# Which engine issues the small copies of the second head group's keys, and in what order SyncE issues two weight loads

## The chip, the cores and the metric

The kernel runs on the 8 cores of one Trainium2 chip; each core computes one of the 8 batch entries, and no core sends anything to another. A core has TensorE (PE in the profile), VectorE (DVE), ScalarE (ACT), GpSimd (POOL) and SyncE (SP). SyncE and ScalarE both issue DMAs, each on a queue of its own; a DMA that ScalarE issues stands in ScalarE's own stream of instructions ("ACTq" in the timeline). The metric is the device time in microseconds (us) of the slowest core.

## The reference, cut to what matters

Four layers run one after the other for each batch entry of 512 tokens by 512 features. The change lies in the attention part of the second.

```
x = _L0_cond_ref(x, theta, phi)                       # rotation of groups of four features
scale, shift = split(silu(_sin_emb(timestep)) @ W_ada + b_ada)
x = _ln(src) * (1.0 + scale) + shift
q = (x @ Wq + bq) ; k = (x @ Wk + bk) ; v = (x @ Wv + bv)      # 16 heads of 32
scores = einsum('bhqd,bhkd->bhqk', q / sqrt(32), k) + attention_bias   # bias: 16 x 512 x 512 floats per core
scores = where(src_mask, -inf, scores)
ctx = einsum('bhqk,bhkd->bhqd', softmax(scores), v)
x = x + (ctx @ Wo + bo)
h = _ln(x) * g2 + beta2
x = x + _gelu2(h @ W1 + b1) @ W2 + b2                 # W1: 512 x 2048, read in four quarters
x = _L2_cond_ref(x, ...)                              # adapter with one of 16 experts
x = _L3_cond_ref(x, ...)                              # finite differences on the 512 x 512 grid
```

## The kernel before, in words

**Units.** Attention is cut into 64 units `u`: 4 groups of 4 heads, in each group 4 tiles of 128 query tokens (a step `s` is one group and one tile, so 16 steps), in each step 4 heads. The loops over `t` on TensorE, VectorE and ScalarE all run over slots; in slot `t` TensorE computes the scores of unit `t` (L852), turns the probabilities of unit `t-3` (L865) and, every fourth slot, forms the context of a step (L881). VectorE adds the bias and finds the maximum (L556). ScalarE takes the turned probabilities of unit `t-3` out of PSUM (L708, three heads of four), then forms the exponentials of unit `t` (L699). There are two PSUM banks for turned probabilities, so TensorE can turn unit `u` only when unit `u-2` was taken out.

**Stacks.** Queries and keys are split into a high and a low part. For a score product in one pass of 96 rows instead of three of 32, they are stacked: for each head, three DMAs of 64 KB (L365, in `stack`) copy rows from the parts to `q_stack` or `k_stack`, SBUF to SBUF. One side of one group is 4 heads, so 12 DMAs. There are two stack buffers, group modulo 2. Units 0 to 7 are computed without stacks (`UNSTACKED`); unit 8 is the first that waits for both stacks of group 0, unit 16 the first that waits for both stacks of group 1, unit 32 for those of group 2.

**Who issues them.** SyncE issues the queries of groups 0 and 1 after its five bias loads, and later the queries and keys of groups 2 and 3 (`STACK_AT`). ScalarE issues the keys of groups 0 and 1, one head in each of slots 0 to 7, behind the exponentials of that slot. Also on ScalarE, behind the copies of slots 6, 10, 14 and so on, stands the load of the bias of a later step (1 MB, L323).

**Weights.** The first quarter of W1 (1 MB, L391, read by VectorE from slot 14 on) and Wo (1 MB, L405), the expert ids, the experts (1 MB) and two rows (0.5 MB) follow on SyncE behind those 24 query copies.

The order on every engine is written out by hand, by slot numbers. The program prints the functions next.

Of the kernel before, what the change touches and what calls it, by code (L numbers as in the profile page):

```python
# [29 lines left out]
GH = P // DH  # L30
# [58 lines left out]
SLOTS = 5  # L89
# [24 lines left out]
def slot_taken(g, which):  # L114

    return slot_project(g, which)[-1] + 1
# [13 lines left out]


W1_ON_POOL = (0, QUARTERS - 1)
W1_AT, W1_LOADED = (14, 30, 43, 53), (SLOTS - 1, 8, 11, 14)
W1_FIRST_REST = 23

ON_POOL = range(3, UNITS, 2)
# [10 lines left out]
def by_rows(array):  # L147
    return array.rearrange("(p t) d -> p t d", t=T)
# [62 lines left out]
def attention(nc, a, shared, h):  # L211


    with ExitStack() as ctx:
# [43 lines left out]
        def q_parts(g):  # L258
            return later_q if g else first_q

        def k_parts(g):
            return later_k if g else first_k
# [44 lines left out]
        STACKS = 16 * 3 * GH  # L307
        FIRST, SECOND = range(GH // 2), range(GH // 2, GH)

        STACK_AT = {SLOTS - 1: [(g, 0, heads) for g in range(2) for heads in (FIRST, SECOND)]}  # L310
        for n in range(2, GROUPS):
            for after, which, heads in zip((3, 4, 5, 6), (0, 0, 1, 1), (FIRST, SECOND) * 2):
                STACK_AT.setdefault((n - 1) * T + after, []).append((n, which, heads))
        bias_tiles = a["fside_Bx16xSxS_0"].rearrange("h (p t) k -> h t p k", t=T)
# [3 lines left out]
        def load_ada(engine, i):  # L318
            engine.dma_start(w_ada[:, i, :], a["L1_cond_W_ada"][i * P:(i + 1) * P]).then_inc(ada_in[i], 16)

        def load_bias(engine, s):
            g, t, slot = s // T, s % T, s % SLOTS
            engine.dma_start(probs[:, slot * GH:(slot + 1) * GH, :],  # L323
                             bias_tiles[g * GH:(g + 1) * GH, t].rearrange("h p k -> p h k")).then_inc(bias_landed[slot], 16)
# [30 lines left out]
        def stack(engine, g, which, heads):  # L355

            parts, out, order = ((q_parts(g), q_stack, (0, 0, 1)), (k_parts(g), k_stack, (0, 1, 0)))[which]
            job = (job_q, job_k)[which](g)
            engine.wait_ge(job_taken, job + 1)
            if g >= 2:  # L360

                engine.wait_ge(scores_ready, (g - 1) * T * GH)
            for head in heads:
                for row, part in enumerate(order):
                    engine.dma_start(out[g % 2][row * DH:(row + 1) * DH, head, :].bitcast(F32),  # L365
                                     parts[part][head * DH:(head + 1) * DH, :].bitcast(F32)).then_inc(stacked[g % 2][which], 16)

        with nc.Block() as block:  # L368
            @block.sync
            def _(sp):  # L370
                sp.dma_start(shared.columns[:, :], a["columns"]).then_inc(trig_in, 16)
                for i in range(2):
                    sp.dma_start(x1[:, i * HX:(i + 1) * HX, :], by_rows(a["x"])[:, i * HX:(i + 1) * HX, :]).then_inc(x_in[i], 16)
                load_ada(sp, 0)
                sp.dma_start(ada_row[:, :], a["L1_cond_b_ada"].rearrange("(o n) -> o n", o=1)).then_inc(row_in, 16)

                def by_tiles(name):
                    return a[name].rearrange("(t p) n -> p t n", p=P)

                load_ada(sp, 2)  # L380
                sp.wait_ge(ada_in[1], 16)
                sp.dma_start(mask_in[:, :, :], by_rows(a["mask"])).then_inc(mask_landed, 16)
                sp.dma_start(raw_k, by_tiles("L1_cond_Wk")).then_inc(raw_in[1], 16)
                sp.dma_start(raw_q, by_tiles("L1_cond_Wq")).then_inc(raw_in[0], 16)
                sp.dma_start(raw_v, by_tiles("L1_cond_Wv")).then_inc(raw_in[2], 16)

                def load_w1(q):

                    if q:
                        sp.wait_ge(shared.w1_split, DT * q)  # L390
                    sp.dma_start(raw[:, :, :], a["L1_cond_W1"][:, q * D:(q + 1) * D].rearrange("(t p) n -> p t n", p=P)).then_inc(shared.w1_in, 16)  # L391

                for s in range(STEPS):
                    if s < SLOTS:
                        load_bias(sp, s)
                    else:
                        sp.wait_ge(probs_turned, GH * (s - SLOTS) + GH)
                    if s == 0:
                        sp.dma_start(rows[:, ROW_BV:ROW_BO + 1, :], a["attention_rows"][ROW_BV:ROW_BO + 1].partition_broadcast(P)).then_inc(rows_in, 16)
                    for group, which, heads in STACK_AT.get(s, []):  # L400
                        stack(sp, group, which, heads)
                    if s in W1_LOADED:
                        load_w1(W1_LOADED.index(s))
                    if s == SLOTS - 1:
                        sp.dma_start(wo[:, :, :], by_tiles("L1_cond_Wo")).then_inc(wo_in, 16)  # L405
                        sp.dma_start(shared.ids[:, :], a["expert_ids"].partition_broadcast(P)).then_inc(shared.expert_in, 16)
                        sp.dma_start(shared.experts[:, :, :], a["experts_t"]).then_inc(shared.expert_in, 16)
                        sp.dma_start(rows[:, ROW_G2:ROW_BETA2 + 1, :], a["attention_rows"][ROW_G2:ROW_BETA2 + 1].partition_broadcast(P)).then_inc(norm_rows_in, 16)

                sp.wait_ge(shared.w1_split, DT * QUARTERS)  # L410
                sp.dma_start(raw[:, :, :], a["L1_cond_W2"][0:D].rearrange("(t p) n -> p t n", p=P)).then_inc(shared.w2_in[0], 16)
# [263 lines left out]
            def _(act):  # L675
# [80 lines left out]
                for t in range(UNITS + TAKE):  # L756
                    for g in range(1, GROUPS):
                        if t == slot_taken(g, 0):
                            round_q(g)
                        if t == slot_taken(g, 1):  # L760
                            round_k(g)
                    if 0 <= t - TAKE < UNITS and (t - TAKE) % GH not in DVE_HEADS:
                        take_turned(t - TAKE)
                    if t < UNITS:
                        exponent(t)
                    if t < 2 * GH:
                        stack(act, t // GH, 1, [t % GH])
                    if t >= TAKE and (t - TAKE) % GH == GH - 1 and (t - TAKE) // GH + SLOTS < STEPS:
                        act.wait_ge(probs_turned, t - TAKE + 1)
                        load_bias(act, (t - TAKE) // GH + SLOTS)  # L770
                    if t >= CONTEXT and (t - CONTEXT) % GH == 0:
                        copy_recip((t - CONTEXT) // GH)
# [822 lines left out]
```

## Time and profile before

| | us |
|---|---|
| runs | 306.24, 307.4, 334.81 (median 307.4) |
| profiled execution | 306.14 |
| its span on the slowest core (core 6) | 304.4 |
| spans of the eight cores | 295.6 to 304.4 |

| engine | busy us | share of the span |
|---|---|---|
| PE | 282.7 | 93% |
| DVE | 216.8 | 71% |
| ACT | 148.5 | 49% |
| POOL | 100.1 | 33% |

The span runs from the first to the last instruction of the slowest core; the profiled execution's own time is 1.74 us longer. PE is busy in nearly the whole span. In the stretch that the change touches, about 40 to 80 us from the span's start, the first group's scores are computed, the values are projected, and the last projections of group 1 and the first of group 2 run beside them.

### The profile page before, as it was taken

Reading aid. Unit: us, or ns where it says so; the run is one execution under the profiler, and the core shown is the slowest. Engines: PE = TensorE matmul, PEld = TensorE weight load, DVE = VectorE, ACT = ScalarE, POOL = GpSimd, SP = SyncE. Lnnn points to the kernel's source line nnn. Section 1 sums busy time; section 2 is a strip of 40 time slices with the busy share of each in tenths; the row PEclk is TensorE's granted clock in tenths of the full one; section 3 lists DMA queues with packets and bytes.
Section 4 is the critical chain, followed back from the end, with each engine's and each line's share of the span. In section 5 each row is a group of like instructions: output and inputs, shape, how many; then the busy total and the mean of one; then the engine's idle time right before and its main releaser. Section 6 shows DMA issues by size and latency. Waiting matters only on the chain. (4 is left out here: it accounts for less than half of the span.)

```text
span 304.4 us, 5303 instructions; the slowest of 8 cores (295.6 to 304.4 us)
## 1 busy us (share of the span) xinstructions
PE 282.7 (93%) x1941; PEld 210.9 (69%) x1941; DVE 216.8 (71%) x464; ACT 148.5 (49%) x297; POOL 100.1 (33%) x96
## 2 busy tenths in 40 slices
PE   7899999989998989887998999999999999998873
PEld 7737877757775766554766799888888878876431
DVE  3196633464886797699688872888874979696993
ACT  4753632247777858655678353656660312122113
POOL 1036499200593360236050220000000334527470
PEclk9979999999999999999899999999999999999989
DMA  6999997699799966986103003874408000010103
GB/s 145 310 345 263 308 301 188 180 298 325 234 281 281 250 194 172 306 233 203 75 5 136 2 0 90 260 277 138 138 2 310 0 0 16 22 36 1 36 0 138
DMA packets 25563, 49.45 MB, mean 162 GB/s; under 512 B 2857, under 2 KB 3381, under 8 KB 25410
## 3 DMA queue, kind: packets, MB, share of 16 engines
q1 hardware_dynamic: 18290, 34.96, 37.7%
q10 hardware_dynamic: 7248, 14.16, 16.2%
q8 instruction: 15, 0.25, 0.4%
q14 instruction: 10, 0.08, 0.1%
HBM read 41.74 MB, written 1.05 MB: 141 GB/s over the span
## 5 line engine op out<-in xcount | busy, mean ns | idle before, releaser
L556 DVE CUSTOM_DVE_ANT_0 at_probs<-shared,at_probs 128x512 f32<-128x512 f32 x64 | 43.7, 686 | 29.2 <-PE shared L857 21.7
L699 ACT ACTIVATE at_probs<-at_probs,at_neg_max 128x512 f32<-128x512 f32 x64 | 46.3, 724 | 28.3 <-DVE at_neg_max L556 27.4
L432 POOL TENSOR_TENSOR at_probs<-at_probs,at_masked_add 128x512 f32<-128x512 f32 x31 | 36.9, 1216 | 55.7 <-DMA at_probs<-in_fside_Bx16xSxS 55.7
L1462 PE MATMUL ff_acc<-weights,ff_act_hi 128*128 128x512 f32 x128 | 42.2, 411 | 0.0
L1004 PE MATMUL shared<-h_hi,weights 128*128 128x512 f32 (+1 forms) x152 | 41.0, 356 | 0.3 <-PEq L368 0.3
L865 PE MATMUL at_ps_p<-padded,at_probs 128*128 128x128 f32 x256 | 39.1, 275 | 2.3 <-ACT at_probs_t L708 2.3
L865 PEld LDWEIGHTS at_ps_p<-padded,at_probs 128*128 128x128 f32 x256 | 31.9, 142 | 11.8 <-issue 5.4
L708 ACT COPY at_probs_t<-at_ps_p 128x512 f32<-128x512 f32 x48 | 27.8, 579 | 19.1 <-PE at_ps_p L865 18.9
L852 PE MATMUL shared<-at_k_stack,at_q_stack 96*128 96x512 f32 x56 | 29.9, 533 | 1.7 <-issue 1.5
L1004 PEld LDWEIGHTS shared<-h_hi,weights 128*128 128x128 f32 x152 | 26.9, 188 | 4.6 <-issue 0.5
L1462 PEld LDWEIGHTS ff_acc<-weights,ff_act_hi 128*128 128x128 f32 x128 | 23.4, 188 | 6.2 <-issue 1.4
L1004 PE MATMUL shared<-h_lo,weights 128*128 128x512 f32 (+1 forms) x76 | 27.0, 356 | 0.0
L1151 POOL TENSOR_TENSOR x<-x,ff_rows 128x512 f32<-128x512 f32 x4 | 6.1, 1536 | 60.2 <-PE ff_ps_t L1423 60.2
L1462 PE MATMUL ff_acc<-weights,ff_act_lo 128*128 128x512 f32 x64 | 25.3, 395 | 0.0
L813 PE MATMUL at_ps_m<-weights 128*128 128x512 f32 x84 | 24.5, 413 | 0.0
L1373 ACT ACTIVATE ff_act<-shared,columns 128x512 f32<-128x512 f32 x16 | 11.0, 690 | 19.8 <-PE shared L1004 19.7
L923 PE MATMUL at_ps_x<-padded 128*128 128x128 f32 x126 | 17.7, 305 | 1.6 <-POOL eps L418 1.6
L1226 DVE TENSOR_TENSOR ff_act_lo<-ff_act,ff_act_hi 128x512 fp32r<-128x512 f32 x16 | 11.0, 690 | 10.8 <-ACT ff_act_hi L1373 10.6
L923 PEld LDWEIGHTS at_ps_x<-padded 128*128 128x128 f32 x126 | 17.2, 220 | 2.1 <-POOL eps L418 1.6
L813 PE MATMUL at_ps_m<-at_wo,at_ctx_t 128*128 128x512 f32 x28 | 15.5, 638 | 2.9 <-DVE x L605 2.7
L881 PE MATMUL at_ps_x<-at_probs_t,at_v_sb 128*32 128x128 f32 x512 | 17.3, 276 | 0.0
L813 PEld LDWEIGHTS at_ps_m<-weights 128*128 128x128 f32 x84 | 14.4, 189 | 2.8 <-issue 0.8
(219 smaller groups left out, 529.3 us busy)
## 6 DMA issues: line engine op xcount, KB each, us to landing
at_probs<-in_fside_Bx16xSxS ACTq DMA_DIRECT2D x11, 1024.0 KB, 8.1
raw<-in_L_cond_W SPq DMA_DIRECT2D x6, 1024.0 KB, 6.2
at_probs<-in_fside_Bx16xSxS SPq DMA_DIRECT2D x5, 1024.0 KB, 19.3
ff_raw<-in_L_cond_W SPq DMA_DIRECT2D x2, 1024.0 KB, 6.2
at_q_stack<-at_q_hi SPq DMA_DIRECT2D x24, 64.0 KB, 4.5
at_w_ada<-in_L_cond_W_ada ACTq DMA_DIRECT2D x2, 512.0 KB, 8.0
x<-in_x SPq DMA_DIRECT2D x2, 512.0 KB, 8.9
at_w_ada<-in_L_cond_W_ada SPq DMA_DIRECT2D x2, 512.0 KB, 12.0
```

Source lines behind the costliest of these rows:

```text
L432: g_.tensor_tensor(tile, tile, masked_add[:, s % T, :], ALU.add).then_inc(bias_masked, 1)
L556: v.tensor_tensor_reduce(tile, ps_s[u % SCORE_BANKS][:, :], tile, -1.0, 3.0e38, ALU.add, ALU.min, neg_max[s % 2][:, head:head + 1]).then_i ...
L699: nc.scalar.activation(tile, tile, ACT.Exp, scale=-1.0, bias=neg_max[s % 2][:, head:head + 1], accum_out=sums[s % 2][:, head:head + 1]).th ...
L708: nc.scalar.copy(probs_t[s % 2][:, head, :, :].rearrange("p t k -> p (t k)"), ps_p[u % 2][:, :]).then_inc(turned_taken[u % 2], 1)
L813: product = nc.tensor.matmul(job_bank(n)[:, :], lhs, rhs, start=(k == 0), stop=(k == len(products) - 1))
L852: product = nc.tensor.matmul(ps_s[u % SCORE_BANKS][:, :], lhs, rhs, start=(k == 0), stop=u in ON_POOL and k == len(products) - 1)
L865: last = nc.tensor.transpose(ps_p[u % 2][:, t * P:(t + 1) * P], probs[:, u % RING, t * P:(t + 1) * P], ident[:, :])
L881: last = nc.tensor.matmul(ps_ctx[s % 2][head * DH:(head + 1) * DH, :], v_sb[:, t, col:col + DH], probs_t[s % 2][:, head, t, :], start=(t = ...
L923: nc.tensor.matmul(ps_ctx[0], ident[:, :], ident[:, :], start=True, stop=True)
L1004: last = nc.tensor.matmul(shared.banks[i % SCORE_BANKS][:, tokens], lhs, rhs, start=(k == 0 and tokens.start == 0), stop=(k == len(pairs) ...
L1226: v.tensor_tensor(acts[1][:, i, :], act32[:, i % 2, :], acts[0][:, i, :].bitcast(F32), ALU.subtract).then_inc(act_split, 1)
L1462: last = nc.tensor.matmul(acc[n % 2][:, :], lhs, rhs, start=(i == 0 and k == 0), stop=(i == FT - 1 and k == 2))
```

## The change

ScalarE issues the key copies of group 0 only (`if t < GH`). The 12 key copies of group 1 go to SyncE. There the order behind the fifth bias load becomes: queries of group 0, first quarter of W1, queries of group 1, Wo, keys of group 1, ids, experts, rows. Number, size and content of all DMAs stay as they were.

```
-W1_AT, W1_LOADED = (14, 30, 43, 53), (SLOTS - 1, 8, 11, 14)
+W1_AT, W1_LOADED = (14, 30, 43, 53), (8, 11, 14)
...
-        STACK_AT = {SLOTS - 1: [(g, 0, heads) for g in range(2) for heads in (FIRST, SECOND)]}
+        STACK_AT = {}
...
                     if s in W1_LOADED:
-                        load_w1(W1_LOADED.index(s))
+                        load_w1(W1_LOADED.index(s) + 1)
                     if s == SLOTS - 1:
+                        stack(sp, 0, 0, range(GH))
+                        load_w1(0)
+                        stack(sp, 1, 0, range(GH))
                         sp.dma_start(wo[:, :, :], by_tiles("L1_cond_Wo")).then_inc(wo_in, 16)
+                        stack(sp, 1, 1, range(GH))
                         sp.dma_start(shared.ids[:, :], a["expert_ids"].partition_broadcast(P)).then_inc(shared.expert_in, 16)
...
-                    if t < 2 * GH:
-                        stack(act, t // GH, 1, [t % GH])
+                    if t < GH:
+                        stack(act, 0, 1, [t])
```

ScalarE's stream in slots 5 to 7, before:

```order
L708 COPY at_probs_t<-at_ps_p 128x512
L699 ACTIVATE at_probs,at_sums<-at_probs,at_neg_max 128x512
L365 DMA at_k_stack<-at_k_hi 32x512
L365 DMA at_k_stack<-at_k_lo 32x512
L365 DMA at_k_stack<-at_k_hi 32x512
L323 DMA at_probs<-in_fside_Bx16xSxS 128x4x512
L708 COPY at_probs_t<-at_ps_p 128x512
L699 ACTIVATE at_probs,at_sums<-at_probs,at_neg_max 128x512
```

and in the changed kernel, where the lines of this part are numbered 4 higher:

```order
L712 COPY at_probs_t<-at_ps_p 128x512
L703 ACTIVATE at_probs,at_sums<-at_probs,at_neg_max 128x512
L323 DMA at_probs<-in_fside_Bx16xSxS 128x4x512
L712 COPY at_probs_t<-at_ps_p 128x512
L703 ACTIVATE at_probs,at_sums<-at_probs,at_neg_max 128x512 x2
```

The three copies of slot 6 (and those of slots 4, 5 and 7, which have the same form) no longer stand between the exponentials and the next copy out of PSUM; the bias load stays.

SyncE's stream, where the load of W1's first quarter stood and stands, before:

```order
L365 DMA at_q_stack<-at_q_hi 32x512 x2
L365 DMA at_q_stack<-at_q_lo 32x512
L391 DMA raw<-in_L_cond_W 128x4x512
L405 DMA at_wo<-in_L_cond_Wo 128x4x512
L406 DMA ids<-in_expert_ids 128x16
L407 DMA experts<-in_experts_t 128x2048
```

and in the changed kernel, from the last query copy of group 1 on:

```order
L365 DMA at_q_stack<-at_q_lo 32x512
L408 DMA at_wo<-in_L_cond_Wo 128x4x512
L365 DMA at_k_stack<-at_k_hi 32x512
L365 DMA at_k_stack<-at_k_lo 32x512
L365 DMA at_k_stack<-at_k_hi 32x512 x2
L365 DMA at_k_stack<-at_k_lo 32x512
L365 DMA at_k_stack<-at_k_hi 32x512 x2
L365 DMA at_k_stack<-at_k_lo 32x512
L365 DMA at_k_stack<-at_k_hi 32x512 x2
L365 DMA at_k_stack<-at_k_lo 32x512
L365 DMA at_k_stack<-at_k_hi 32x512
L410 DMA ids<-in_expert_ids 128x16
```

W1's first quarter has moved 12 copies forward, between the queries of group 0 and of group 1; 12 key copies now stand between Wo and the ids.

## Rows read from the trace of the kernel before

**Rows 1.** The page, slowest core: span, then busy time of each engine.
```profile
span 304.4 us, 5303 instructions; the slowest of 8 cores (295.6 to 304.4 us)
...
PE 282.7 (93%) x1941; PEld 210.9 (69%) x1941; DVE 216.8 (71%) x464; ACT 148.5 (49%) x297; POOL 100.1 (33%) x96
```

**Rows 2.** Span and mean granted TensorE clock of three cores.
```profile
core 3: 303.9 us, clock 0.980
core 4: 295.6 us, clock 0.995
...
core 6: 304.4 us, clock 0.983
```

**Rows 3.** Waits of PE, core 6: us in total, times, longest.
```profile
PE at_ps_p L865 <- ACT at_probs_t L708: 2.3, 3, 1.1
...
PE shared L852 <- issue: 1.5, 1, 1.5
```

**Rows 4.** Timeline of PE, core 6: start, us, instruction, [idle before <-releaser].
```profile
65.55 0.66 PE L865 MATMUL at_ps_p<-padded,at_probs 128*128 128x128 f32 x4
65.96 0.48 PE L852 MATMUL shared<-at_k_stack,at_q_stack 96*128 96x512 f32 x1
...
66.86 0.48 PE L852 MATMUL shared<-at_k_stack,at_q_stack 96*128 96x512 f32 x1
68.49 0.63 PE L865 MATMUL at_ps_p<-padded,at_probs 128*128 128x128 f32 x4 [1.14 <-ACT at_probs_t L708]
...
79.33 0.47 PE L852 MATMUL shared<-at_k_stack,at_q_stack 96*128 96x512 f32 x1
...
107.51 0.47 PE L852 MATMUL shared<-at_k_stack,at_q_stack 96*128 96x512 f32 x1 [1.53 <-issue]
```

**Rows 5.** Timeline of ACT, core 6, slots 6 and 7.
```profile
65.64 0.72 ACT L699 ACTIVATE at_probs<-at_probs,at_neg_max 128x512 f32<-128x512 f32 x1
...
66.42 0.61 ACTq L365 DMA_DIRECT2D at_k_stack<-at_k_hi  x1
67.08 0.64 ACTq L323 DMA_DIRECT2D at_probs<-in_fside_Bx16xSxS  x1
67.76 0.58 ACT L708 COPY at_probs_t<-at_ps_p 128x512 f32<-128x512 f32 x1 [1.31 <-PE at_ps_p L865]
```

**Rows 6.** Line L365, core 6: ns of one issue (min/median/max), first and last start.
```profile
L365 SPq DMA_DIRECT2D at_q_stack<-at_q_hi x24: 507/594/1710, 47.7 to 119.8; - x24
...
L365 ACTq DMA_DIRECT2D at_k_stack<-at_k_hi x8: 514/587/617, 59.2 to 69.1; - x8
```

**Rows 7.** Timeline of SyncE's queue, core 6: start, us, DMA.
```profile
47.75 1.34 SPq L365 DMA_DIRECT2D at_q_stack<-at_q_hi  x2
...
55.64 0.59 SPq L391 DMA_DIRECT2D raw<-in_L_cond_W  x1
...
79.16 1.15 SPq L365 DMA_DIRECT2D at_q_stack<-at_q_hi  x2
...
91.62 0.51 SPq L365 DMA_DIRECT2D at_k_stack<-at_k_hi  x1
...
102.79 0.51 SPq L365 DMA_DIRECT2D at_k_stack<-at_k_hi  x1
```

**Rows 8.** DMA issues, core 6, 50 to 54 us: KB, median us to landing.
```profile
at_k_stack<-at_first_k_hi ACTq DMA_DIRECT2D x2, 64.0 KB, 2.0
```

**Rows 9.** The same, last key copy of group 1: core 6, then core 3.
```profile
at_k_stack<-at_k_hi ACTq DMA_DIRECT2D x1, 64.0 KB, 10.2
...
at_k_stack<-at_k_hi ACTq DMA_DIRECT2D x1, 64.0 KB, 11.9
```

**Rows 10.** Last issue of group 1's keys and first stacked product, core 3.
```profile
70.04 0.60 ACTq L365 DMA_DIRECT2D at_k_stack<-at_k_hi  x1
...
82.05 0.47 PE L852 MATMUL shared<-at_k_stack,at_q_stack 96*128 96x512 f32 x1 [1.55 <-issue]
```

**Rows 11.** The same product on core 5, timeline of PE.
```profile
80.11 0.47 PE L852 MATMUL shared<-at_k_stack,at_q_stack 96*128 96x512 f32 x1 [0.76 <-issue]
```

**Rows 12.** Busy us by engine in a stretch, core 6, then clock, DMA share, GB/s.
```profile
40.00:60.00 20.00, 20.00 (x86) 14.01 (x85) 7.58 (x17) 5.94 (x13) 15.29 (x14) 1.00 0.77 207
60.00:70.00 10.00, 8.86 (x76) 5.96 (x79) 4.93 (x15) 4.16 (x10) 0.00 (x0) 1.00 1.02 309
```

## The prediction

> **What bounds the kernel now.** I read the page first. TensorE is busy 282.7 us of a span of 304.4, VectorE 71% and ScalarE 49% [rows 1]. So a microsecond counts only where it takes idle time from TensorE, and ScalarE matters only at the places where TensorE waits for it. Then the cores: spans go from 295.6 to 304.4 us, and with them goes the mean granted clock (1.0 is 2.4 GHz), 0.995 on core 4 against 0.983 and 0.980 on cores 6 and 3 [rows 2]. The time is that of the slowest core, so the reader should see that 8.8 us between cores that do the same work is far more than any term below.
>
> Then TensorE's waits. On core 6 it waited three times for the copy out of PSUM on ScalarE, 2.3 us in all, 1.1 the longest, and once 1.5 us for something that the view calls issue [rows 3]. The timeline places them. The longest of the first kind stands at 68.49 us: 1.14 us idle before unit 6 is turned, released by ScalarE's copy [rows 4]. The 1.5 stands at 107.51, at the first product of group 2, which waits for stacks to land.
>
> What held the copy that ended at about 68.3? It is the copy of unit 4, whose turning started on TensorE at 65.55 and took 0.66, so its input was there at 66.21 [rows 4]. The copy started at 67.76 [rows 5]. In between ScalarE ran the exponentials of slot 6 from 65.64 to 66.36, and its sequencer issued three key copies, the last from 66.42 to 67.03, and the bias load from 67.08 to 67.72, before it came to the copy. One issue of a key copy takes ScalarE 0.59 us in the median [rows 6]. ScalarE was thus busy with issuing, which the page doesn't count as busy.
>
> The second place is the landing of the same keys. On core 6 the last of them was issued at 69.1 (the last start in [rows 6]) and landed 10.2 us later [rows 9], at 79.3; unit 16, the first that needs them, ran at 79.33 [rows 4]. There the landing is just in time. On core 3 the last was issued at 70.04, took 11.9 us [rows 9], landed at 81.94, and TensorE started unit 16 at 82.05 after 1.55 us idle [rows 10]. Core 5 lost 0.76 us at the same product [rows 11]. So issuing these keys from ScalarE costs twice: in ScalarE's stream, and at unit 16.
>
> **The change part by part.**
>
> ScalarE, removed: 12 key copies, 12 x 0.59 = 7.1 us of issuing [rows 6]. Most of it lies in times when ScalarE would wait for TensorE or VectorE anyway; what is on the path is the 1.14 us. Without the three copies of slot 6 the bias load is issued in the place of the first of them and is over 3 x 0.6 = 1.8 us earlier, at 65.9; then the copy of unit 4 waits only for the end of the exponentials, 65.64 + 0.72 = 66.36, and starts at about 66.4 instead of 67.76. TensorE followed the start of that copy by 68.49 - 67.76 = 0.73 us, so it would be free to turn unit 6 at 67.1. Its product before that ends at 66.86 + 0.48 = 67.34 [rows 4]. The whole 1.14 us goes, and nothing new stands there: minus 1.14 us.
>
> Unit 16, core 6: TensorE arrives 1.14 us earlier, at about 78.2, which the old landing at 79.3 would have taken back entirely. This is where the other half of the change decides. SyncE now issues from 47.75, where the first query copy of group 1 stood, W1's first quarter (0.59, with the gap 0.63), then 12 query copies. In the trace these 12 took from 47.75 to the load of W1 at 55.64 [rows 7], 7.9 us or 0.66 each, so they end at 56.3; Wo to 56.9; 12 key copies at 0.66 to 64.8. Their last start is thus about 64.2 against 69.1, 4.9 us earlier. Landing 10.2 us later as now gives 74.4, 3.8 us ahead of 78.2; with core 3's 11.9 it is 76.1, still ahead. With 2.0 us, the landing of a key copy between 50 and 54 us [rows 8], it is 66.2. Which holds doesn't change the sum. Cost on core 6: nothing, and the cover is 2.1 to 12 us wide. On cores 3 and 5 another 1.55 and 0.76 us go, but neither is the core that sets this execution's end, and core 3 would then be at 303.9 - 2.6 = 301.3.
>
> W1's first quarter is read by VectorE from slot 14 and has until 79 us; it moves from 55.64 to 47.75, into a stretch where the DMA engines were 0.77 busy, and out of the stretch from 60 to 70 in which they were full at 1.02 [rows 12]. It is early either way: no term. Wo is issued at 56.3 as before. Ids, experts and rows are issued about 8 us later, done by about 67.5; SyncE's next duty is at 79.16 [rows 7], 1.14 us earlier now, so it has 10 us to spare.
>
> What could get worse is group 0's keys. ScalarE issues them from 43 to 56.5 us, and in place of an empty queue they now find W1 beside them. Unit 8 needs them at 65.96 [rows 4]. Bounds from the rows: a landing of 2.0 us [rows 8] puts the last at 58.5, one of 11.9 [rows 9] at 68.4. I take the nearer: the load beside them is one of 1 MB, then Wo, while the 11.9 was measured behind four loads and a bias load. Cost 0; at the far bound 2.4 us.
>
> Behind 80 us nearly everything is tied to TensorE's progress by waits, the copies of group 2 too, so their wait at 107.51 should stay about as long, and the gain is carried to the end.
>
> **Sum.** 306.14 - 1.14 = 305.0 us against the profiled execution. That one stands 1.3 us below the median of the runs shown, 307.4, which has one run at 334.81 above it. The two undisturbed runs and the profiled one, 306.24, 307.4 and 306.14, have a mean of 306.6; minus 1.14 and 0.2 for the executions in which a core like core 3 ends last gives 305.3, and that is my number. Note for the chances that 2% is about what a measurement of this kernel can tell from no change, 6.1 us here.
>
> **Rivals.**
>
> A, nothing gained, 306.6. The wait at 107.51 could depend on the DMA engines and not on TensorE, and then it grows by what was won before it. For it: the row names no engine as the releaser [rows 4], as those at unit 16 did not where a landing was late [rows 10, 11]. Against: its copies are issued behind waits on units that TensorE must have turned. The same result comes if the end is set by another core or a lower clock. The Trainium skill (DMA: Bandwidth & Descriptors, "Issuing engines are not separate DMA queues") says that spreading issues over engines saves only the issuing sequencer's time, "which is usually small relative to the DMA itself"; by that the gain would be about none. By that rule's second half, the trace doesn't agree: 0.59 us an issue, three in a row, cost TensorE most of 1.14 us.
>
> B, more gained, 303.5. The end is often set by a core of a lower clock, and such a core arrives at unit 16 behind saturated DMA engines. If the slowest is one like core 3, it wins 1.1 + 1.55 = 2.7 us; with some of the wait at 107.51 relieved too, 3.1. For it: core 3 is only 0.5 us behind core 6 [rows 2]. Against: core 6 was the slowest.
>
> C, slower than before, 309.4. SyncE's queue becomes the late one. Between 48 and 65 us it has 24 copies and two loads to issue, and single issues there reach 1.71 us [rows 6]. When it issued the 12 keys of group 2 beside loads, the first started at 91.62 and the last at 102.79 [rows 7], 1.0 us apiece, some of that a wait. At 1.0 us each the last key copy of group 1 starts at 47.75 + 1.26 + 23 = 72.0 and lands, with 10.2, at 82.2: 4.0 us after 78.2. That takes back the gain and adds 2.9, so 306.6 + 2.9 = 309.5. It decides from 0.8 us an issue on: (78.2 - 10.2 - 49.0) / 23 = 0.83. Against it: with only bias loads behind it SyncE kept 0.66.
>
> D, group 0's keys land late by W1 beside them: at the far bound 2.4 us, less the gain, 307.9.
>
> **Chances.** Forecast 0.50, A 0.22, B 0.17, C 0.06, D 0.05. Only C at issue times near the longest would pass 2% upward, and only a luckier clock on all slow cores would pass it downward. So faster by over 2% 0.03, within 2% 0.94, slower 0.03. The range: from 302.8 (B with the lower of the undisturbed runs, 306.14 - 3.1, and a little) to 308.3 (A and most of D, with the higher undisturbed run, 307.4, and 0.3% more); C and the rest are left out.
>
> **What would show it.** Right: no idle time near 67.3 us ahead of turning unit 6 on any core; ScalarE's copy of unit 4 at about 66.5; key copies of group 1 on SyncE ending near 65 us, and no wait at unit 16 on cores that had one. Wrong: an idle at unit 8 (group 0's keys), an issue time on SyncE above 0.8 us, a wait at unit 16, or at 107 us a wait that has grown by about a microsecond.

## The result and the profile after

The changed kernel takes 305.51 us in the median of 12 runs (304.45 to 319.14); the kernel before, run again beside it, 307.47 (12 runs, 305.98 to 334.81). The ratio is 0.9943, 95% interval 0.9916 to 0.997: faster by 1.7 us, a change of less than 2%. In a second timing, on another occasion, the ratio was 0.9938 (0.9891 to 0.9984). Executions in which the cores of a die run at a lower clock are left out of the ratios, and such cores out of the averages by core below.

The profiled execution took 305.51 us, span 303.7 us. Its page, slowest core (columns as in [rows 1]):

```profile
span 303.7 us, 5303 instructions; the slowest of 8 cores (297.6 to 303.7 us)
...
PE 281.0 (93%) x1941; PEld 211.0 (69%) x1941; DVE 214.4 (71%) x464; ACT 148.6 (49%) x297; POOL 100.8 (33%) x96
```

The cores again, spans and granted clock:

```profile
core 3: 300.7 us, clock 0.989
core 4: 300.4 us, clock 0.986
core 5: 303.7 us, clock 0.980
core 6: 300.9 us, clock 0.985
```

Core 5 is now the slowest. Core 6 went from 304.4 to 300.9 us, core 4 from 295.6 to 300.4. The mean of the eight spans is 300.6 in both profiled executions, so a comparison of two spans tells nothing of 1.7 us here. What can be compared is a stage, on each core: the time from the start of one unit's score product on TensorE to that of another.

The first place of the prediction, on core 5: TensorE from unit 8 on, then unit 16 and unit 32 (timeline, start, us).

```profile
64.22 0.66 PE L869 MATMUL at_ps_p<-padded,at_probs 128*128 128x128 f32 x4
64.63 0.48 PE L856 MATMUL shared<-at_k_stack,at_q_stack 96*128 96x512 f32 x1
...
65.53 0.48 PE L856 MATMUL shared<-at_k_stack,at_q_stack 96*128 96x512 f32 x1
65.85 0.60 PE L869 MATMUL at_ps_p<-padded,at_probs 128*128 128x128 f32 x4
...
76.82 0.47 PE L856 MATMUL shared<-at_k_stack,at_q_stack 96*128 96x512 f32 x1
...
107.10 0.58 PE L856 MATMUL shared<-at_k_stack,at_q_stack 96*128 96x512 f32 x1 [4.80 <-issue]
```

and ScalarE in slots 6 and 7:

```profile
63.44 0.59 ACT L712 COPY at_probs_t<-at_ps_p 128x512 f32<-128x512 f32 x1 [0.35 <-PE at_ps_p L869]
63.74 0.42 ACTq L323 DMA_DIRECT2D at_probs<-in_fside_Bx16xSxS  x1
...
64.91 0.59 ACT L712 COPY at_probs_t<-at_ps_p 128x512 f32<-128x512 f32 x1 [0.17 <-PE at_ps_p L869]
```

The turning of unit 6, which stood behind 1.14 us of idle time [rows 4], now follows its neighbour after 0.32 us without a gap: 65.53, then 65.85. The copy of unit 4 starts at 64.91, when its input (64.22 + 0.66) is there. Against the start of unit 8 it comes 0.28 us later; before, 67.76 - 65.96 = 1.80.

But the last row has 4.80 us of idle time where core 6 had 1.53 and core 5 1.95. The waits at units 16 and 32, and the stages between them, averaged over the cores of each profiled execution (us; a stage is the difference of two starts, a wait the idle time in brackets at that product):

| kernel | cores | unit 8 to 16 | wait at 16 | unit 16 to 32 | wait at 32 | unit 8 to 32 |
|---|---|---|---|---|---|---|
| before | 8 | 13.70 | 0.34 | 27.98 | 1.88 | 41.68 |
| changed | 8 | 12.23 | 0.22 | 28.92 | 2.94 | 41.15 |

Units 8 to 16 became 1.47 us shorter. Units 16 to 32 became 0.94 us longer, and the longer wait at unit 32, 1.06, accounts for it. That wait is for the last key copy of group 2. Counted from the start of unit 16, SyncE issued it after 22.9 us before and after 22.5 now, in the mean of eight cores; it landed 5.0 us after its issue before and 6.4 us after it now (8.2 on core 5, which waited longest). The sums, 27.9 and 28.8, are the two stages within 0.1 us.

The longer wait has a second cost. On core 5 of the changed kernel the granted clock fell in the three us from the start of unit 32; on core 6 before it did not (busy us by engine, then clock, DMA share, GB/s):

```profile
107.10:110.10 3.00, 3.00 (x10) 2.29 (x11) 1.78 (x6) 0.81 (x2) 0.34 (x2) 0.53 0.76 204
```
```profile
107.51:110.51 3.00, 3.00 (x34) 2.38 (x38) 3.00 (x7) 1.46 (x5) 2.22 (x2) 1.00 0.98 335
```

It fell so on six of the eight cores of the changed kernel, and on two of eight before. From unit 32 to unit 48 the eight cores take 30.94 us in the mean; before it was 29.84.

The rest is about the new loads' landing. On SyncE's queue, core 5:

```profile
45.53 0.59 SPq L391 DMA_DIRECT2D raw<-in_L_cond_W  x1
...
54.44 0.57 SPq L408 DMA_DIRECT2D at_wo<-in_L_cond_Wo  x1
...
61.91 0.77 SPq L365 DMA_DIRECT2D at_k_stack<-at_k_hi  x1
...
63.33 0.44 SPq L411 DMA_DIRECT2D experts<-in_experts_t  x1
```

and the landings of W1's quarter, of Wo, and of the last key copy of group 1 (core 5, KB, us from issue to landing):

```profile
raw<-in_L_cond_W SPq DMA_DIRECT2D x1, 1024.0 KB, 15.2
...
at_wo<-in_L_cond_Wo SPq DMA_DIRECT2D x1, 1024.0 KB, 16.1
...
at_k_stack<-at_k_hi SPq DMA_DIRECT2D x1, 64.0 KB, 14.8
```

On the same core before, W1's quarter landed after 7.2 us and Wo after 12.1. Core 5 is one of the worst: over the eight cores W1's quarter landed after 9.4 to 16.6 us (before 5.9 to 8.1), the last key copy of group 1 after 3.1 to 14.8 (before 7.0 to 11.9). SyncE issues as forecast (8.9 us from W1 to Wo), the last key starts 2.7 us ahead of unit 8 where it came 3.1 us behind it [rows 4, 6], but it lands 14.8 us later, at 76.7, and unit 16 runs at 76.82: on this core just in time, where before it was 0.76 us late [rows 11].

### The profile page after: what moved, and what is told of

Read it like the earlier page. It is cut to its first block and busy times, and to the rows that moved or that the text cites. A ratio compares the mean times of both kernels' runs of the same rounds, so it can differ in the third digit from the quotient of the medians.

```text
span 303.7 us, 5303 instructions; the slowest of 8 cores (297.6 to 303.7 us)
## 1 busy us (share of the span) xinstructions
PE 281.0 (93%) x1941; PEld 211.0 (69%) x1941; DVE 214.4 (71%) x464; ACT 148.6 (49%) x297; POOL 100.8 (33%) x96
## 3 DMA queue, kind: packets, MB, share of 16 engines
q10 hardware_dynamic: 6672, 13.37, 15.3%
HBM read 41.74 MB, written 1.05 MB: 141 GB/s over the span
## 5 line engine op out<-in xcount | busy, mean ns | idle before, releaser
L703 ACT ACTIVATE at_probs<-at_probs,at_neg_max 128x512 f32<-128x512 f32 x64 | 46.4, 726 | 27.3 <-DVE at_neg_max L560 27.0
L436 POOL TENSOR_TENSOR at_probs<-at_probs,at_masked_add 128x512 f32<-128x512 f32 x31 | 37.6, 1236 | 59.5 <-DMA at_probs<-in_fside_Bx16xSxS 59.4
L712 ACT COPY at_probs_t<-at_ps_p 128x512 f32<-128x512 f32 x48 | 27.9, 581 | 20.0 <-PE at_ps_p L869 19.7
L856 PE MATMUL shared<-at_k_stack,at_q_stack 96*128 96x512 f32 x56 | 29.8, 532 | 4.8 <-issue 4.8
L817 PE MATMUL at_ps_m<-weights 128*128 128x512 f32 x84 | 25.2, 423 | 0.0
L1377 ACT ACTIVATE ff_act<-shared,columns 128x512 f32<-128x512 f32 x16 | 11.1, 692 | 19.9 <-PE shared L1008 19.7
L927 PE MATMUL at_ps_x<-padded 128*128 128x128 f32 x126 | 16.7, 293 | 1.6 <-POOL eps L422 1.6
L856 PEld LDWEIGHTS shared<-at_k_stack,at_q_stack 96*128 96x128 f32 x56 | 10.7, 191 | 10.4 <-issue 8.5
L927 PEld LDWEIGHTS at_ps_x<-padded 128*128 128x128 f32 x126 | 16.2, 209 | 2.1 <-POOL eps L422 1.6
```

The costliest lines, as they stand in the source:

```text
L436: g_.tensor_tensor(tile, tile, masked_add[:, s % T, :], ALU.add).then_inc(bias_masked, 1)
L703: nc.scalar.activation(tile, tile, ACT.Exp, scale=-1.0, bias=neg_max[s % 2][:, head:head + 1], accum_out=sums[s % 2][:, head:head + 1]).th ...
L712: nc.scalar.copy(probs_t[s % 2][:, head, :, :].rearrange("p t k -> p (t k)"), ps_p[u % 2][:, :]).then_inc(turned_taken[u % 2], 1)
L817: product = nc.tensor.matmul(job_bank(n)[:, :], lhs, rhs, start=(k == 0), stop=(k == len(products) - 1))
L856: product = nc.tensor.matmul(ps_s[u % SCORE_BANKS][:, :], lhs, rhs, start=(k == 0), stop=u in ON_POOL and k == len(products) - 1)
L927: nc.tensor.matmul(ps_ctx[0], ident[:, :], ident[:, :], start=True, stop=True)
```

## The experiments

**Theory 1**: the price was ScalarE's sequencer, which can't start the copy that TensorE waits for while it issues. **Theory 2**, formed when the wait at unit 32 was seen: part of the gain is given back because experts and rows, 1.5 MB issued 8 us later than before, now fill the DMA engines after unit 16, so group 2's keys land later. Rivals stand with each run. In all of them the stages are read as above; this is the whole table. The last column is the ratio to the kernel before, where enough executions could be compared; it rests on 9 executions of the changed kernel, 7 of after_third, 2 of keys_last, 3 of experts_late_keys2_early, 11 of before_cleared and 10 of copies_first. Each stage is read from one execution per row.

| kernel | cores | 8 to 16 | wait 16 | 16 to 32 | wait 32 | 8 to 32 | ratio |
|---|---|---|---|---|---|---|---|
| before | 8 | 13.70 | 0.34 | 27.98 | 1.88 | 41.68 | |
| changed | 8 | 12.23 | 0.22 | 28.92 | 2.94 | 41.15 | 0.9943 |
| after_again | 4 | 12.04 | 0.00 | 28.98 | 3.46 | 41.02 | |
| after_third | 8 | 11.95 | 0.00 | 28.29 | 2.20 | 40.24 | 0.9938 |
| w1_early_only | 4 | 14.21 | 0.80 | 27.82 | 1.92 | 42.03 | |
| issue_cost_only | 2 | 13.32 | 0.00 | 29.20 | 2.72 | 42.52 | |
| keys_moved_only | 8 | 11.95 | 0.00 | 30.32 | 4.45 | 42.27 | |
| keys_last | 6 | 13.69 | 1.61 | 28.65 | 1.94 | 42.34 | 1.0116 |
| experts_late | 8 | 12.26 | 0.28 | 28.11 | 2.09 | 40.37 | |
| group2_keys_early | 8 | 12.59 | 0.56 | 27.51 | 1.49 | 40.10 | |
| experts_late_keys2_early | 8 | 12.07 | 0.09 | 26.63 | 0.82 | 38.70 | 0.9930 |
| before_cleared | 8 | 13.25 | 0.00 | 26.14 | 0.52 | 39.39 | 0.9946 |
| copies_first | 8 | 11.95 | 0.00 | 27.13 | 1.20 | 39.08 | 0.9932 |

**The changed kernel again**, no edit.

> The changed kernel itself, once more, so that its stages can be read from a second execution. Theory 1 (the gain is made between units 8 and 16 and partly given back at unit 32): the stretch from the start of unit 8 to that of unit 16 takes 11.95 to 12.2 us on cores without a wait at unit 16, against 13.3 to 15.0 before; the wait at unit 32 is 2.3 us or more on most cores, against a mean of 1.9 before; the time is 1 to 2.5 us below the kernel before. Rival (the gain is carried whole, and the longer wait at unit 32 in the first profile was chance): the wait at unit 32 is back at 1.1 to 2.8 us with a mean near 1.9.

> The changed kernel a third time, beside the two kernels of this call. Theory 2 (backlog): unit 8 to unit 16 in 11.95 us on cores without a wait at unit 16, wait at unit 32 with a mean of about 3 us; time 0.5 to 2.5 us below the kernel before. Rival: a mean wait at unit 32 near the 1.9 us of before.

Measured: 11.95 or 11.96 us from unit 8 to 16 on 11 of the 12 cores; the wait at unit 32 3.46 and 2.20 us in the mean. Only the first meets the 3 us of theory 2; the second, 2.20, lies between theory and rival. Over the three executions the mean wait, each core once, is (8 x 2.94 + 4 x 3.46 + 8 x 2.20) / 20 = 2.75 against 1.88. It is longer, by 0.3 to 1.6 us from execution to execution. The landing of group 2's last key copy goes with it: 6.4, 6.8 and 5.7 us in the three, 5.0 before. So does the clock: it fell after unit 32 on 13 of these 20 cores, on 2 of 8 before. The 15 cores where it fell took 31.3 us from unit 32 to 48 in the mean, the 13 others 29.8.

**Only the order of the loads.** ScalarE keeps the keys; SyncE issues queries 0, W1, queries 1, Wo.

```
-                    if t < GH:
-                        stack(act, 0, 1, [t])
+                    if t < 2 * GH:
+                        stack(act, t // GH, 1, [t % GH])
...
-                        stack(sp, 1, 1, range(GH))
```

> Only the other half of the change: W1's first quarter between queries 0 and 1 on SyncE; ScalarE still issues the keys of groups 0 and 1 in slots 0 to 7. Theory 1: the idle of 1.1 us ahead of turning unit 6 is back on every core; the keys of group 1 land somewhat earlier than before (under 10.2 us for the last) since less is queued beside them, so the waits at unit 16 shrink from 0.4 to 1.6 us to under 0.5; the time is that of the kernel before less 0 to 0.7 us. Rival (the loads' place is what brings the gain): the time is the changed kernel's, 1.2 us or more below before.

The idle time ahead of unit 6's turning is back, and on core 1 unit 16 waits more, not less (timeline of PE):

```profile
65.21 0.63 PE L868 MATMUL at_ps_p<-padded,at_probs 128*128 128x128 f32 x4 [0.99 <-ACT at_probs_t L711]
77.92 0.47 PE L855 MATMUL shared<-at_k_stack,at_q_stack 96*128 96x512 f32 x1 [1.71 <-issue]
```

Cores 0 and 2, which did not wait at unit 16, take 13.46 and 13.37 us from unit 8 to 16, as before. So the order of the loads brings none of the gain in that stage. The expectation that the waits at unit 16 shrink failed: they were 0, 1.71, 0 and 1.50 us on four cores, mean 0.80 against 0.34. What can be read is four cores of one execution; there is no ratio.

**Only the move of the keys.** SyncE: queries 0, queries 1, keys 1, then W1 and Wo.

```
                         stack(sp, 0, 0, range(GH))
-                        load_w1(0)
                         stack(sp, 1, 0, range(GH))
-                        sp.dma_start(wo[:, :, :], ...
                         stack(sp, 1, 1, range(GH))
+                        load_w1(0)
+                        sp.dma_start(wo[:, :, :], ...
```

> ScalarE issues the keys of group 0 only, as in the change, but SyncE issues queries 0, queries 1, keys 1 and only then W1's first quarter and Wo. Theory 1 (the gain comes from ScalarE's stream, the order of the weight loads is of no account): no idle ahead of turning unit 6, the stretch from unit 8 to unit 16 takes 12.0 us, no wait at unit 16, and the time is the changed kernel's within 0.7 us. Rival (the place of the loads matters): 3.5 MB of loads are issued together from about 64 us, beside the bias loads of steps 5 and 6, so bias or W1 lands late and VectorE or GpSimd holds TensorE up between units 14 and 24; the time is over 1 us longer than the changed kernel's.

Units 8 to 16 take 11.95 us on all eight cores and none waits at unit 16: for that stage the place of the loads is of no account, as theory 1 has it. But then four loads in a row, 3.5 MB from about 62 us on, meet the bias loads, and the wait at unit 32 is 4.45 us, 2.6 above before. From 6 to 30 us behind the start of unit 16 the mean DMA share is 1.01 to 1.06 in every slice of three us, where before it fell to 0.74 and 0.86 in the last two; group 2's last key copy lands after 7.9 us instead of 5.0. Waits of PE on its core 0, 60 to 110 us:

```profile
PE shared L856 <- issue: 4.8, 1, 4.8
PE at_ps_p L869 <- ACT at_probs_t L712: 0.3, 1, 0.3
```

The rival was right that the place matters, wrong on where: not between units 14 and 24, but at unit 32. The stretch from 8 to 32 is 0.6 us longer than before and 1.1 to 2.0 longer than in the changed kernel's first and third execution. This is what putting W1 and Wo between the copies is worth in that stretch; the time itself can't be compared here.

**Only the issuing.** The changed kernel, with 12 DMAs of 16 bytes on ScalarE where the key copies stood.

```
+                    if GH <= t < 2 * GH:
+                        for n in range(3 * (t - GH), 3 * (t - GH) + 3):
+                            act.dma_start(spare[:, 4 * n:4 * n + 4], shared.columns[0:1, 0:4]).then_inc(spare_in, 16)
```

> The changed kernel, but in the place of each of the 12 key copies that it took from ScalarE there stands a DMA of 16 bytes from a constant into a spare tile that nobody reads; the keys themselves are issued by SyncE as in the change. Theory 1 (ScalarE's sequencer time is the price): each such issue takes about 0.6 us as a copy of 64 KB does, the idle of about 1.1 us ahead of turning unit 6 is back, there is no wait at unit 16, and the time is about 1.1 us above the changed kernel's. Rival (the price was the copies' size or their traffic): the issues are much shorter than 0.5 us, the idle stays away, and the time is the changed kernel's.

The 12 issues (ns, min/median/max) and the place on PE, core 2:

```profile
L775 ACTq DMA_DIRECT2D at_spare<-columns x12: 574/592/1143, 56.4 to 66.2; - x12
```
```profile
65.62 0.63 PE L874 MATMUL at_ps_p<-padded,at_probs 128*128 128x128 f32 x4 [1.06 <-ACT at_probs_t L713]
```

An issue of 16 bytes holds ScalarE for 0.592 us, one of 64 KB for 0.587 [rows 6]; the idle time is back at 1.06 us, units 8 to 16 take 13.23 and 13.41 us on the two cores that can be read, and unit 16 does not wait. The price is the issue, not the traffic. That settles theory 1 for this stage; the time itself can't be compared.

**Keys behind the loads.** SyncE: queries 0, W1, queries 1, Wo, ids, experts, rows, keys 1.

```
                         sp.dma_start(wo[:, :, :], ...
-                        stack(sp, 1, 1, range(GH))
                         sp.dma_start(shared.ids[:, :], ...
                         sp.dma_start(shared.experts[:, :, :], ...
                         sp.dma_start(rows[:, ROW_G2:ROW_BETA2 + 1, :], ...
+                        stack(sp, 1, 1, range(GH))
```

> The changed kernel with the 12 key copies of group 1 behind ids, experts and rows on SyncE, not ahead of them: queries 0, W1, queries 1, Wo, ids, experts, rows, keys 1. Theory 2 (what is given back at unit 32 is a backlog in the DMA engines: experts and rows, 1.5 MB, are issued 8 us later than before and fill the engines after unit 16, when they had slack before): with these loads 7.9 us earlier again the DMA share in the six us after unit 16 falls from about 1.0 towards 0.8, and the wait at unit 32 from a mean of 3 us to about 2; the keys, issued last from about 57.5 to 65.5 us, land after up to 10 us, so units 16 may wait 0 to 1 us. The time is within 1 us of the changed kernel's. Rival (the wait at unit 32 grows because TensorE comes earlier and the landing of group 2's keys is bound to the engines whatever is queued before): the wait stays at 3 us or more, and the DMA share after unit 16 stays at 1.0.

The wait at unit 32 is back at 1.94 us, and the DMA share in the six us after unit 16 at 0.80 to 0.93 on the four cores that did not wait at unit 16, against 0.91 to 1.02 on the eight cores of the changed kernel and 0.74 to 0.85 before: theory 2's sign. In slices of three us from the start of unit 16 the mean DMA share is 0.60, 0.99, 0.65 before, 0.94, 1.02, 0.90 in the changed kernel and 0.62, 1.05, 0.65 on these four cores. TensorE comes to unit 16 as early there as in the changed kernel (11.95 to 12.23 us from unit 8), and yet waits only 1.54 us at unit 32; from unit 8 to 32 it takes 39.93 us. So on these cores the rival, that the wait grows because TensorE comes earlier, does not hold. But two cores wait at unit 16 for 4.76 and 4.91 us, far over the 0 to 1 expected, since their last key copy lands after 16.8 and 16.5 us, and the kernel is the only one slower than before, 1.0116 (1.004 to 1.0192), not within 1 us of the changed kernel as expected.

```profile
81.39 0.76 PE L856 MATMUL shared<-at_k_stack,at_q_stack 96*128 96x512 f32 x1 [4.91 <-issue]
```

**Experts and rows in the last step.**

```
                         stack(sp, 1, 1, range(GH))
+                    if s == STEPS - 1:
                         sp.dma_start(shared.ids[:, :], ...
```

> The changed kernel with ids, experts and rows (1.5 MB) issued by SyncE in its last step of attention, near 130 us, where the DMA engines have room; they are read only after attention or at its end. Theory 2 (backlog): the DMA share after unit 16 falls to 0.85 or less, the wait at unit 32 falls below 2 us, and the time is 1 to 2 us below the changed kernel's. Rival: wait at unit 32 and time stay as in the changed kernel, or the loads are missed at the end of attention and the time grows.

The six us after unit 16, on core 5 before, on core 5 of the changed kernel and on core 4 of this one (busy us by engine, then clock, DMA share, GB/s):

```profile
80.11:86.11 6.00, 6.00 (x66) 4.66 (x67) 5.69 (x13) 3.87 (x10) 5.13 (x5) 1.00 0.83 265
```
```profile
76.82:82.82 6.00, 6.00 (x67) 4.65 (x67) 4.97 (x16) 4.52 (x12) 3.18 (x3) 1.00 1.00 323
```
```profile
74.63:80.63 6.00, 5.93 (x68) 4.62 (x68) 5.91 (x17) 4.76 (x13) 4.49 (x4) 1.00 0.72 213
```

The share falls from 1.00 to 0.72, over eight cores from a range of 0.91 to 1.02 to one of 0.47 to 0.87. The mean wait at unit 32 falls to 2.09 us, not below 2, and 8 to 32 takes 40.37 us, 0.8 below the changed kernel's first execution and 0.1 above its third. The backlog is real and of the expected place; its share of the longer wait can't be told closer than that. One core waited 2.24 us at unit 16. No ratio exists.

**Second half of group 2's keys one step earlier.**

```
-            for after, which, heads in zip((3, 4, 5, 6), (0, 0, 1, 1), (FIRST, SECOND) * 2):
+            for after, which, heads in zip((3, 4, 5, 5) if n == 2 else (3, 4, 5, 6), (0, 0, 1, 1), (FIRST, SECOND) * 2):
```

> The changed kernel, but SyncE issues the second half of group 2's keys one step earlier (behind the first half, step 9 and not step 10, without the wait for unit 24's turning). Theory 2 says the landing takes as long but starts earlier: the last issue comes 3 to 4 us earlier, the wait at unit 32 shrinks by as much, to 0 or 1 us, and the time falls by 1 to 3 us. Rival (the engines are the bound, so copies issued earlier only land after more us): the last copy's landing grows from 6 to 8 us or more, the wait at unit 32 shrinks by less than 1 us, and the time stays within 0.7 us of the changed kernel's.

The last issue comes 18.7 to 19.9 us behind the start of unit 16 on seven cores instead of 21.3 to 23.5, and lands after 6.9 to 7.8 us on six of them instead of about 6: part of what is issued earlier is lost to the landing, most is kept. On core 3 it landed after 11.5 us, and unit 32 waited 4.42 us there. The mean wait at unit 32 falls from 2.94 to 1.49 us. On core 1 unit 16 waited 4.46 us, though nothing ahead of it differs from the changed kernel: SyncE stood 4.28 us in the first two copies behind W1's quarter, and the last key was issued at 65.09, after unit 8. No ratio exists.

**Both edits together.**

> Both of the two edits before. Theory 2: no wait at units 16 and 32, and the time is 2 to 4 us below the changed kernel's if nothing takes the wait's place. Rival: some later wait (group 2's context or the early output products on VectorE) grows by what is won, and the time is within 1 us of the changed kernel's.

The wait at unit 32 is 0.82 us, 8 to 32 takes 38.70 us, 1.5 to 2.5 below the changed kernel. The ratio is 0.9930 (0.9896 to 0.9964), some 0.4 us below the changed kernel's and inside its interval. So the 2 to 4 us expected did not come, and the rival stands for the time: most of what is won by unit 32 does not come out at the end.

**The kernel before with both edits.** Against the last kernel, group 1's keys go back to ScalarE, and W1's quarter goes back behind the queries of group 1. So both halves of the change are taken back, and this is the kernel before with the two edits; the expectation below, which has W1 between queries 0 and 1, says it otherwise.

```
                         stack(sp, 0, 0, range(GH))
-                        load_w1(0)
                         stack(sp, 1, 0, range(GH))
+                        load_w1(0)
                         sp.dma_start(wo[:, :, :], ...
-                        stack(sp, 1, 1, range(GH))
...
-                    if t < GH:
-                        stack(act, 0, 1, [t])
+                    if t < 2 * GH:
+                        stack(act, t // GH, 1, [t % GH])
```

> The kernel experts_late_keys2_early with the keys of group 1 given back to ScalarE (slots 4 to 7): experts and rows late, second half of group 2's keys one step earlier, W1 between queries 0 and 1. It shows what the move of the keys is worth where no backlog eats it. Theory 1 and 2 together: unit 8 to unit 16 takes 13.3 us or more, again 1.3 us above, the wait at unit 32 is as small as there (about 0.8 us), and the time is 1 to 1.5 us above that of experts_late_keys2_early. Rival: group 1's keys on ScalarE's own queue land in time and unit 32 waits less, so the time is the same.

Units 8 to 16 take 13.25 us against 12.07, as expected; units 16 to 32 26.14 against 26.63, the wait 0.52 against 0.82. So even with the backlog cleared, 0.5 of the 1.2 us seems to be given back by unit 32; a likely reason, not shown, is that TensorE arrives earlier at keys that do not land earlier by as much. The ratio 0.9946 (0.9912 to 0.998) can't be told from 0.9930, nor from the changed kernel's 0.9943: the two edits without the change are worth as much as the change without them, and together they are not worth the sum. Part of what became of the time is seen in the waits of PE between units 32 and 48, here core 2, and core 4 of the kernel before, the longest and the shortest of their kernels from unit 32 to 48:

```profile
PE at_ps_m L817 <- DVE x L609: 3.2, 3, 2.4
PE at_ps_x L893 <- DVE at_recip L586: 0.8, 1, 0.8
```
```profile
PE at_ps_m L813 <- DVE x L605: 0.9, 3, 0.4
```

TensorE's idle time between units 32 and 48, mean of eight cores, was 1.8 us before, 2.2 in the changed kernel, 2.6 in the one with both edits, 3.1 here. The waits for VectorE's additions of the early output products to x make 1.6, 2.1, 1.9 and 2.2 of it, those for at_recip 0, 0, 0.4 and 0.7. So about 1 us of what is won turns into waits for VectorE.

**Small copies first, loads after.** SyncE: queries 0, queries 1, keys 1, W1, Wo; the rest late; second half of group 2's keys early.

> SyncE issues all small copies first (queries 0, queries 1, keys 1), then W1 and Wo; ids, experts and rows in the last step; second half of group 2's keys in step 9. Theory 2: copies with no load beside them land in 2 to 3 us, so no core waits at unit 16 (the mean wait was 0.1 to 0.3 us with the loads between them); 2 MB of loads from 63 us on leave a backlog smaller than the 3.5 MB that gave 4.45 us at unit 32 and larger than none, so the wait there is 1 to 2.5 us; the time is 1 to 3 us below the kernel before. Rival: W1's quarter, issued at 63 and landing after up to 19 us, is late for VectorE's slot 14, which holds the bias additions up; unit 16 to 32 takes over 30 us.

No core waits at unit 16, the wait at unit 32 is 1.20 us, 8 to 32 takes 39.08 us, median 305.16 us, ratio 0.9932 (0.9896 to 0.9969). The rival did not come: unit 16 to 32 takes 27.13 us. The interval covers the changed kernel's ratio, so a version that beats the changed kernel in the metric was not shown. The mean of the eight cores' spans is a quieter measure than the slowest core. In the timing that had all four side by side it is 301.66 us before (22 executions), 300.75 in the changed kernel (7), 300.41 in before_cleared (11) and 299.78 here (10), each with a standard error of 0.2 to 0.3. By the mean core this version is 1.0 us ahead of the changed kernel.

## Why the prediction was right, point by point, and where it missed

- **The time**: 305.51 measured, 305.3 forecast, in the range of 302.8 to 308.3. The ratio of 0.9943 makes 1.7 us (0.9 to 2.6) where the sum had 1.14 and the number 1.3. That it came so close is in part luck: the stage before unit 16 won more than the sum had, and the stages behind it lost some, which the sum had at nothing.
- **ScalarE, minus 1.14 us**: right, and a little small. Cores that did not wait at unit 16 take 13.25 to 13.37 us from unit 8 to 16 before (core 6: 79.33 - 65.96 [rows 4]) and 11.95 after: 1.3 to 1.4 us. The missing 0.2 us is time that the trace counts as busy, since TensorE's ends are modelled in it: between the starts of unit 9's product and unit 6's turning there were 1.63 us, now 0.32, a difference of 1.31. The copy did start when its input was there. issue_cost_only shows that it was the issue.
- **Unit 16, nothing on core 6 with a cover of 2.1 to 12 us**: the issuing was as forecast, 0.65 to 0.71 us apiece from W1 to the last key; the landing was not. I took 10.2 and 11.9 us as the far ends, measured behind other loads; with a load of 1 MB ahead of the copies in the same queue the last landed after 14.8 us on core 5 and 13.7 on core 3. On these two cores the cover was nothing, and on core 3 unit 16 waited 1.73 us, longer than before; on the six others it was 1.2 to 10.3 us, and no core waited in the two later executions. Over the 20 cores the mean wait is 0.09 us where it was 0.34 before: 0.25 us, about the 0.2 that the number had for it. Timeline of core 3:

```profile
63.59 0.58 SPq L365 DMA_DIRECT2D at_k_stack<-at_k_hi  x1
```
```profile
77.39 0.47 PE L856 MATMUL shared<-at_k_stack,at_q_stack 96*128 96x512 f32 x1 [1.73 <-issue]
```

- **W1 "no term", ids, experts and rows "8 us later" and to spare**: this is the step that failed. I asked only whether each load is early enough for its reader. W1's landing grew from a mean of 7.1 us to 13.9 in the first execution and 9.3 in the third, and 1.5 MB moved into the time after unit 16, where the mean DMA share of the first three us went from 0.60 to 0.94. Its readers did not mind, the copies of group 2 did. This was to be worked out from [rows 12] as engine time: the engines were full at 1.02 between 60 and 70 us, so what is issued 8 us later there ends later too.
- **"The wait at 107.51 should stay about as long"**: wrong. It grew from 1.88 to 2.94, 3.46 and 2.20 us in the three executions, where rival A let it grow by what was won before it. Rival A's first half is what happened, though by way of a slower landing and not because TensorE came earlier (keys_last); its time, 306.6, is not. Nor was the gain carried to the end: by unit 32 the stages show 0.5, 0.7 and 1.4 us won, and by unit 48, after the fall of the clock, 0.6 lost, 1.5 lost and 1.0 won (means of 8, 4 and 8 cores, against the one execution before). The ratios give 1.7 and 1.9. Between the two stands the mean of the eight spans in the later timing, 301.66 before and 300.75 after: 0.9 us, with a standard error of 0.3. How much of the 1.4 us of the first stage comes out at the end is known no closer than that.
- **Group 0's keys, cost 0**: right, but with far less to spare than the 7 us of the nearer bound. From unit 0 to unit 8 it is 24.98 us on core 6 before and 24.97 on core 5 after. The 2.0 us of [rows 8] holds for copies issued before 54 us; the last one, issued 10 us ahead of unit 8, landed after 6.2 to 8.9 us already before (6.8 on core 6) and after 5.5 to 9.0 in the changed kernel, so one core had 1 us left.
- **Rival B** (more gained) asked for the waits at units 16 and 32 to go. The first nearly did, the second grew. **Rival D** did not come. **Rival C** is headed 309.4 where its own sum gives 309.5.
- **Rival C** (SyncE's queue too late) itself did not come, since SyncE kept its pace; but its result, keys late at unit 16, came by way of the landing, in keys_last, and made that kernel slower than before.
- **The Trainium skill's sentence** (DMA: Bandwidth & Descriptors, "Issuing engines are not separate DMA queues"), that several issuers save only the sequencer's time, agrees with these runs: what issue_cost_only put back on ScalarE was the sequencer's time, 0.59 us an issue for 16 bytes and for 64 KB. Its "usually small relative to the DMA itself" agrees too, as a ratio: 0.59 us against landings of 2.0 to 14.8 us. Here the prediction read it wrongly when it said that the trace doesn't agree. What is small beside the DMA was not small on ScalarE's stream, where three issues and their place ahead of the copy cost 1.3 us of TensorE's time.

## What to carry to other kernels

An engine that issues small DMAs between its own work pays some 0.6 us for each, uncounted in its busy time; look for copies out of PSUM that start later than their input was ready, and give the issuing to an engine that waits anyway. When DMAs are moved in a queue, ask not only whether each arrives for its own reader, but what it does to everything that lands after it while the engines are full. And a gain of a microsecond ahead of a wait for a landing must be followed past that wait before it is counted, and past the stage behind it, where a longer wait can bring the clock down.

## What the runs showed of the hardware that was not expected

- A DMA of 16 bytes occupies ScalarE's sequencer as long as one of 64 KB: 0.592 and 0.587 us in the median.
- A load of 1 MB with small copies issued behind it on the same queue often lands late: W1's quarter after 5.9 to 8.1 us before, after 6.7 to 16.6 on the 20 cores of the changed kernel, up to 19.0 on core 1 of group2_keys_early. Where all small copies went first (keys_moved_only, copies_first) it took 5.2 to 7.6 us, and group 1's last key copy landed after 2.1 to 2.3; in the changed kernel, behind W1 and Wo, that copy took 2.0 to 14.8.
- After 4.91 us of idle at unit 16 in keys_last, TensorE's granted clock stood at 0.50 for the next six us, that is at the lower of its levels, 1.2 GHz (core 1, columns as above), and at 0.52 after 4.46 us on core 1 of group2_keys_early. After the waits at unit 32 it fell too, on 15 of the 28 cores in the profiles before and of the changed kernel: their waits were 1.82 to 5.33 us, those of the 13 others 1.12 to 2.73. A late key copy thus costs more than its wait: in keys_last units 16 to 32, less the wait at unit 32, take 27.3 and 27.5 us on the two cores that waited at unit 16, and 26.3 to 26.7 on the four others.

```profile
81.39:87.39 6.00, 6.00 (x42) 4.58 (x46) 2.96 (x9) 2.11 (x5) 2.52 (x3) 0.50 0.49 138
```
